# Attention weights transposed on VectorE and moved within SBUF, in place of TensorE transposes

## The diff under test

The attention weights are normalised in place in `probs`. VectorE transposes them by 32x32 squares in one instruction per graph (128x1536 fp32) into `turned`, and SyncE then issues 16 transfers per graph from SBUF to SBUF, each of 32 partitions with 1536 bytes, which put the squares where they belong in `attn_t`. The 12 TensorE transposes of attention per graph and the three copies of their results by ScalarE are gone, and attending comes one step later. The bias of V moves from VectorE to GpSimd, behind a copy of the V product out of PSUM by ScalarE. The two PSUM banks that held transposed attention join the two for products, so that these are used in a ring of four. The order of the operations in a step is new on every engine, and the rings of `x_in` and `v_rows` are longer. The rest of the diff writes the same loops without the outer count of bodies.

```diff
...
-USES = ["av", "qk0", "o", "qk1", "h_t", "qk2", "v"]
+SQUARE = 32
+
+BANKS = 4
+
+
+
+USES = ["av", "h_t", "qk0", "o", "qk1", "qk2", "v"]
+
+AHEAD = {"av": -3, "h_t": 4, "o": -3, "v": 2}
...
-        attn = sb("attn", [2, HEADS, nodes])
-        attn_t = sb("attn_t", [2, HEADS, nodes])
+
+
+        turned = sb("turned", [2, squares, HEADS, SQUARE])
+        attn_t = sb("attn_t", [2, squares, HEADS, SQUARE])
...
-        ps_attn = [ctx.enter_context(nc.psum_tensor(f"ps_attn{n}", [128, 512], F32)) for n in range(2)]
-        ps_turn = [ctx.enter_context(nc.psum_tensor(f"ps_turn{n}", [128, 512], F32)) for n in range(2)]
+        ps_turn = [ctx.enter_context(nc.psum_tensor(f"ps_turn{n}", [128, 512], F32))
+                   for n in range(BANKS)]
...
+            def move(graph):
+                b = graph % 2
+                sp.wait_ge(s_turned, graph + 1)
+
+                wait(sp, s_av, graph - 1)
+                for i in range(squares):
+                    for j in range(squares):
+                        sp.dma_start(attn_t[j * SQUARE:(j + 1) * SQUARE, b, i, :, :],
+                                     turned[i * SQUARE:(i + 1) * SQUARE, b, j, :, :]).then_inc(s_moved[b], DMA)
...
+            def step(s):
+                if there(s + 3):
+                    load_adj(s + 3)
+                if there(s - 3):
+                    store(s - 3)
+                if there(s + 10):
+                    load_x(s + 10)
+                if there(s - 1):
+                    move(s - 1)
...
+            def normalise(graph):
+                pool.wait_ge(s_factor, graph + 1)
                 b = graph % 2
                 for t in range(tiles):
                     of = slice(t * quads, (t + 1) * quads)
                     nc.gpsimd.tensor_tensor(
-                        attn[:, b, of, :], probs[:, b, of, :],
+                        probs[:, b, of, :], probs[:, b, of, :],
                         factor[:, b, of].unsqueeze(2).to_broadcast([128, quads, nodes]),
                         ALU.mult).then_inc(s_attn, 1)
 
-            def step(body, s):
-                if there(body, s + 5):
-                    scale_of_h(body, s + 5)
-                elif there(body, s + 4):
-                    wait_for_h(body, s + 4)
-                if not there(body, s + 5) and there(body, s - 1):
-                    add_bo(body, s - 1)
-                if there(body, s + 4):
-                    make_h(body, s + 4)
-                if there(body, s + 5):
-                    root_of_h(body, s + 5)
-                if there(body, s - 1):
-                    normalise(body, s - 1)
-                    if there(body, s + 5):
-                        add_bo(body, s - 1)
+            def bias_v(graph):
+                if graph == 0:
+                    pool.wait_ge(s_bv, DMA)
+                pool.wait_ge(s_v_raw, graph + 1)
+                nc.gpsimd.tensor_tensor(v_rows[:, graph % V_RING, :], v_rows[:, graph % V_RING, :],
+                                        bv_rows[:], ALU.add).then_inc(s_v_out, 1)
+
+            def step(s):
+                if there(s - 1):
+                    normalise(s - 1)
+                if there(s + 6):
+                    scale_of_h(s + 6)
+                if there(s + 5):
+                    make_h(s + 5)
+                if there(s + 6):
+                    root_of_h(s + 6)
+                if there(s - 2):
+                    add_bo(s - 2)
+                if there(s + 1):
+                    bias_v(s + 1)
...
+                before = turn(s, name) - BANKS
+                while before >= turn(-4, USES[0]):
                     step, n = before // len(USES), USES[before % len(USES)]
-                    if made(body, step, n):
+                    if made(step, n):
                         if n == "av":
-                            pe.wait_ge(s_o_lo, count(body, step - 2, 1, 1))
+                            pe.wait_ge(s_o_lo, step + AHEAD[n] + 1)
                         elif n == "o":
-                            pe.wait_ge(s_out, count(body, step - 2, 1, 1))
+                            pe.wait_ge(s_out, step + AHEAD[n] + 1)
                         elif n == "h_t":
-                            pe.wait_ge(s_h_lo, count(body, step + 4, 1, 1))
+                            pe.wait_ge(s_h_lo, step + AHEAD[n] + 1)
                         elif n == "v":
-                            pe.wait_ge(s_v_out, count(body, step + 2, 1, 1))
+                            pe.wait_ge(s_v_raw, step + AHEAD[n] + 1)
                         else:
-                            pe.wait_ge(s_qk_out, count(body, step + PAIR, tiles, int(n[-1]) + 1))
+                            pe.wait_ge(s_qk_out, tiles * (step + PAIR) + int(n[-1]) + 1)
                         break
-                    before -= 2
+                    before -= BANKS
                 return in_bank(s, name)
...
-            def transpose_attn(body, graph, t):
-                n = graph * tiles + t
-                pe.wait_ge(s_attn, count(body, graph, tiles, t + 1))
-
-                wait(pe, s_attn_t_out, count(body, graph, tiles, t - 1))
-                for j in range(quads):
-                    last = nc.tensor.transpose(ps_attn[n % 2][:, j * nodes:(j + 1) * nodes],
-                                               attn[:, graph % 2, t * quads + j, :], identity[:])
-                last.then_inc(s_attn_t, 1)
-
-            def attend(body, s):
-                graph = s - 2
-                ps = bank(body, s, "av")
-                pe.wait_ge(s_attn_t_out, count(body, graph + 1, tiles))
-                pe.wait_ge(s_v_out, count(body, graph, 1, 1))
+            def attend(s):
+                graph = s + AHEAD["av"]
+                ps = bank(s, "av")
+                pe.wait_ge(s_moved[graph % 2], DMA * moves * (graph // 2 + 1))
+                pe.wait_ge(s_v_out, graph + 1)
                 for t in range(tiles):
                     for j in range(quads):
                         c = (t * quads + j) * head
                         last = nc.tensor.matmul(ps[j * head:(j + 1) * head, t * nodes:(t + 1) * nodes],
-                                                v_rows[:, graph % RING, c:c + head],
-                                                attn_t[:, graph % 2, t * quads + j, :],
+                                                v_rows[:, graph % V_RING, c:c + head],
+                                                attn_t[:, graph % 2, :, t * quads + j, :],
                                                 start=True, stop=True)
                 last.then_inc(s_av, 1)
...
+            def step(s):
+                pair_ahead = there(first_of(s) + PAIR)
+                if there(s - 3):
+                    attend(s)
+                if there(s):
+                    make_scores(s)
+                if there(s + 4):
+                    transpose_h(s)
                 if pair_ahead:
-                    project_qk(body, s, 0)
-                if there(body, s - 2):
-                    project_out(body, s)
+                    project_qk(s, 0)
+                if there(s - 3):
+                    project_out(s)
                 if pair_ahead:
-                    project_qk(body, s, 1)
-                if there(body, s + 4):
-                    transpose_h(body, s)
-                if there(body, s - 1):
-                    transpose_attn(body, s - 1, 0)
-                if pair_ahead:
-                    project_qk(body, s, 2)
-                if there(body, s - 1):
-                    transpose_attn(body, s - 1, 1)
-                    transpose_attn(body, s - 1, 2)
-                if there(body, s + 2):
-                    project_v(body, s)
+                    project_qk(s, 1)
+                    project_qk(s, 2)
+                if there(s + 2):
+                    project_v(s)
...
-            def copy_attn_t(body, graph, t):
-                n = graph * tiles + t
-                act.wait_ge(s_attn_t, count(body, graph, tiles, t + 1))
-
-                wait(act, s_av, count(body, graph - 1))
-                nc.scalar.activation(attn_t[:, graph % 2, t * quads:(t + 1) * quads, :],
-                                     ps_attn[n % 2][:].rearrange("p (j n) -> p j n", j=quads),
-                                     ACT.Copy).then_inc(s_attn_t_out, 1)
-
-            def exponentials(body, graph, places):
+            def copy_v(s):
+
+                graph = s - 1 + AHEAD["v"]
+                act.wait_ge(s_v, graph + 1)
+                wait(act, s_av, graph - V_RING + 1)
+                nc.scalar.activation(v_rows[:, graph % V_RING, :], in_bank(s - 1, "v")[:, 0:width],
+                                     ACT.Copy).then_inc(s_v_raw, 1)
+
+            def exponentials(graph, places):
                 b = graph % 2
                 for place in places:
                     h = EXP_ORDER[place]
                     if place == 0:
 
-                        wait(act, s_attn, count(body, graph - 1, tiles))
```

(225 more changed lines are left out.)

231 lines of the change are left out of this document (91 added, 140 removed).

## What the kernel has to compute

```python
h = jnp.maximum(_layernorm(x, axis=-1), 0.0)
q = (h @ Wq.T).reshape(B, N, 12, 32)
k = (h @ Wk.T).reshape(B, N, 12, 32)
v = (h @ Wv.T + bv).reshape(B, N, 12, 32)
a = jnp.einsum('bnhd,bmhd->bhnm', q, k) * 384 ** (-0.5) + adj[:, None, :, :]
pad_mask = jnp.all(a == 0, axis=-1)
a = jnp.where(pad_mask[..., None], -jnp.inf, a)
a = jnp.nan_to_num(jax.nn.softmax(a, axis=-1))
o = jnp.einsum('bhnm,bmhd->bnhd', a, v).reshape(B, N, 384)
return x + o @ Wo.T + bo
```

## Where the time went without the edit

| what | busy us | share of the span |
|---|---|---|
| PE (TensorE matmul) | 1277.4 | 98% |
| DVE (VectorE) | 922.1 | 71% |
| ACT (ScalarE) | 1054.5 | 81% |
| POOL (GpSimd) | 707.7 | 54% |
| DMA queue q1, share of the 16 engines | | 15.0% |
| exponential, ACT L502, 128x128, 1536 times | 597.8 | 395 ns each |
| bias of the scores, DVE L619, 128x128, 1536 times | 336.7 | 283 ns each |
| copy of transposed attention, ACT L488, 128x512, 384 times | 214.9 | 597 ns each |
| normalise, POOL L268, 128x512, 384 times | 389.3 | 1042 ns each |

### Its profile

The page is one execution under the profiler, slowest core; times in us unless marked ns, Lnnn a source line. Parts: engine busy times, 40 slices in busy tenths (PEclk is TensorE's granted clock), DMA queues, the critical chain, the costliest instruction groups (busy, mean ns, idle before and its releaser), DMA issues.

```text
span 1304.7 us, 40843 instructions
## 1 busy us (share of the span) xinstructions
PE 1277.4 (98%) x13824; PEld 1198.8 (92%) x13824; DVE 922.1 (71%) x4228; ACT 1054.5 (81%) x4101; POOL 707.7 (54%) x1033
## 2 busy tenths in 40 slices
PE   5999999999999999999999999999999999999996
PEld 5899999999999999999999999999999999999995
DVE  4777777777777777777777777777777777777764
ACT  3888888888888888888888888888888887888885
POOL 3555555555555555555555555555555555655643
PEclk9999999999999999999999999999999999999998
DMA  4111111111111111111111111111111111111100
GB/s 141 32 52 44 50 53 44 44 56 47 44 50 52 45 50 52 44 44 58 45 44 51 52 44 50 52 45 44 58 45 44 51 52 44 50 52 44 39 29 26
DMA packets 57389, 64.10 MB, mean 49 GB/s; under 512 B 6240, under 2 KB 57184, under 8 KB 57184
## 3 DMA queue, kind: packets, MB, share of 16 engines
q1 hardware_dynamic: 57184, 61.50, 15.0%
HBM read 36.31 MB, written 25.17 MB: 47 GB/s over the span
## 4 chain that ended last, share of the span: by engine, by line
PE 97%; ACT 1%; DVE 1%; DMA 0%; issue 0%; SPq 0%; ACTq 0%; DVEq 0%
PE ps_turn L337 65%; PE ps_attn L399 13%; PE ps_scores L386 9%; PE ps_turn L411 8%; PE ps_turn L350 3%; ACT probs L502 1%; DMA w_q<-in_L_gnn_Wq 0%; ACT qk_t L478 0%; DVE scores L619 0%; ACT attn_t L488 0%; DVE o_lo L649 0%; ACT o_hi L514 0%; DVE w_q_lo L573 0%; DVE w_k_lo L577 0%; SPq L181 0%
## 5 line engine op out<-in xcount | busy, mean ns | idle before, releaser
L502 ACT ACTIVATE probs<-scores,minus_max 128x128 f32<-128x128 f32 x1536 | 597.8, 395 | 18.1 <-DVE minus_max L619 6.8
L268 POOL TENSOR_TENSOR attn<-probs,factor 128x512 f32<-128x512 f32 x384 | 389.3, 1042 | 242.4 <-DVE factor L642 242.4
L619 DVE CUSTOM_DVE_ANT_0 scores<-ps_scores,adj_in 128x128 f32<-128x128 f32 x1536 | 336.7, 283 | 1.3 <-issue 0.7
L478 ACT ACTIVATE qk_t<-ps_turn 128x256 f32<-128x256 f32 x384 | 145.6, 379 | 187.3 <-PE ps_turn L337 172.3
L502 ACT ACTIVATION_READ_ACCUMULATOR probs<-scores,minus_max 128x1 f32 x1536 | 296.9, 193 | 0.0
L628 DVE TENSOR_REDUCE max_abs<-scores 128x12 f32<-128x1536 f32 x128 | 224.3, 1752 | 4.2
L488 ACT ACTIVATE attn_t<-ps_attn 128x512 f32<-128x512 f32 x384 | 214.9, 597 | 4.7 <-PE ps_attn L399 4.5
L230 POOL TENSOR_TENSOR var_eps<-mean_var,eps_column 128x1 f32<-128x1 f32 x128 | 26.5, 207 | 344.1 <-DVE mean_var L592 344.1
L399 PE MATMUL ps_attn<-identity,attn 128*128 128x128 f32 x1536 | 210.2, 273 | 1.9 <-ACT attn_t L488 1.6
L598 DVE SCALAR_TENSOR_TENSOR h_lo<-ps_turn,h_hi 128x384 fp32r<-128x384 f32 x128 | 71.4, 558 | 177.9 <-ACT h_hi L469 177.9
L337 PE MATMUL ps_turn<-h_hi,w_q_hi 128*128 128x256 f32 x576 | 175.4, 305 | 5.8 <-DVE h_lo L598 4.3
(11 more groups left out here) (51 smaller groups left out, 2728.7 us busy)
## 6 DMA issues: line engine op xcount, KB each, us to landing
x_in<-in_x SPq DMA_DIRECT2D x128, 192.0 KB, 2.4
out_rows_dram<-out_rows SPq DMA_DIRECT2D x128, 192.0 KB, 1.9
adj_in<-in_adj SPq DMA_DIRECT2D x128, 64.0 KB, 2.2
w_q<-in_L_gnn_Wq SPq DMA_DIRECT2D x1, 576.0 KB, 5.0
w_k<-in_L_gnn_Wk SPq DMA_DIRECT2D x1, 576.0 KB, 6.8
w_v<-in_L_gnn_Wv SPq DMA_DIRECT2D x1, 576.0 KB, 7.8
w_o<-in_L_gnn_Wo SPq DMA_DIRECT2D x1, 576.0 KB, 7.8
bv_rows<-in_L_gnn_bv SPq DMA_DIRECT2D x1, 192.0 KB, 8.1
```

The source lines that it names most:

```text
L268: nc.gpsimd.tensor_tensor(attn[:, b, of, :], probs[:, b, of, :], factor[:, b, of].unsqueeze(2).to_broadcast([128, quads, nodes]), ALU.mult ...
L478: nc.scalar.activation(qk_t[:, first // PAIR % 2, tile, :, :], in_bank(s, f"qk{n}")[:, 0:PAIR * nodes].rearrange("p (g n) -> p g n", g=PAI ...
L502: last = nc.scalar.activation(probs[:, b, h, :], scores[:, b, h // quads, h % quads, :], ACT.Exp, scale=-1.0, bias=minus_max[:, b, h // qu ...
L619: last = nc.vector.tensor_tensor_reduce(out=scores[:, graph % 2, t, j, :], in0=ps_scores[j][:, t * nodes:(t + 1) * nodes], in1=adj_in[:, p ...
```

## Measured

Slower: a run takes 23.9% more time than it did.

The changed kernel takes 1620.1 us, the median of 4 runs (1619.67 to 1620.57), against 1307.1 us before in the same comparison: a ratio of 1.239, with a 95% interval of 1.237 to 1.241. It is slower by 313 us. One graph takes 12.2 us in place of 9.88.

What follows compares the result with a forecast made beforehand. TensorE bounds the kernel before at 9.88 us per graph; without transposes 8.57 remains, but a VectorE-ScalarE loop needs 8.7, so 8.8 was expected: 1307 - 138 + 6 (longer drain) = 1175 us, range 1145 to 1250.

Steps and rivals of the forecast that it cites:

- the price of an issue: SyncE's queue: 16 moves at the store's 0.34 us take 5.4 us per graph, 7.0 of 8.8 with others, hidden.
- the 8.8 us forecast: Whole pipeline: expected time per graph after the change, instead of 9.88 us.
- The rival: SyncE's queue: closely following issues at 0.92 us, 16 taking 14.7 us per graph, kernel some 2090 us; chance of slower 0.15.
- their 1.31 us per graph: TensorE: taking the attention transposes off its path saves 0.44 + 0.87 = 1.31 us per graph, leaving 8.57.
- VectorE's transpose: VectorE: transpose of 128x1536 priced like the reduce, 1.75 us; at twice that, VectorE's 10.1 us sets the pace, about 1345 us.
- ScalarE, GpSimd and VectorE kept up: Other engines have room: 8.2, 5.5 and 7.2 us per graph before; VectorE rises to 8.4, almost TensorE's new time.
- a loop through VectorE and ScalarE: From one graph's last exponential: VectorE about 2.8 us, then ScalarE's exponentials and copies about 5.9 us, 8.7 us per graph.

## Afterwards

### Why the prediction was wrong: sixteen issues cost 10.6 us of SyncE's queue per graph, not 5.4

The prediction gave 1175 us (1145 to 1250) for a kernel that takes 1620.1 us, and a chance of 0.83 that it would be faster.

**The main cause.** SyncE's queue sets the pace of the changed kernel. Per graph it issues 16 moves in 10.59 us and three loads and stores in 1.6 us, 12.26 us with gaps of at most 0.1 us, where TensorE needed 9.88 us before. That this alone makes the 1620 us is shown from both sides. The kernel before, with 16 moves per graph added that nothing reads, took 1618.3 us. The changed kernel with four moves of 128 partitions in place of 16 of 32, which leaves the squares in their old partitions (so that its results are wrong) but moves the same bytes, took 1132.8 us, a ratio of 0.867 to the kernel before (0.865 to 0.869).

**The step that failed: the price of an issue.** The prediction counted the issues on SyncE's queue, which was the right sum to make, but priced each move at the 0.34 us of one store to HBM and got 7.0 us per graph with the others. That store stood alone, with an idle queue before it. Three things were wrong with the price. An issue that follows another at once takes longer: the same loads and stores went from 0.33 and 0.34 us to 0.43 us in the changed kernel. An issue with both ends in SBUF takes longer again, 0.59 us as the median. And between issues there are 0.04 us, and now and then a longer issue (up to 2.6 us; why is open), so that 16 average 0.66 us. At the price of loads the 16 would only just have cost nothing against the kernel before: with 16 more loads of the same shape per graph it took 1306.8 us, no change, but its queue went round in 9.69 us per graph. That is more than the 8.8 us forecast. An estimate from it for the changed kernel, not tested by a run, is 9.69 x 128 + 51 us, about 1290 us, with the 51 us that it spends beyond 128 x 12.26: the forecast of 1175 us would have failed without the extra cost of moves within SBUF too.

**The rival was the right one, with the wrong size.** The prediction named the queue of SyncE as the strongest way to a slower kernel, but at 0.92 us per issue and 2090 us, read from one load behind another, and so the case looked remote. What would have decided it is the bound: with 1.6 us of other issues and TensorE at 9.88 us, any price above (9.88 - 1.6)/16 = 0.52 us per move makes the kernel slower. The rows at hand were 0.34 and 0.92 us, on either side of it, and a chance of 0.15 was too small for that. The 0.92 us was also misread: it is one instance of a load whose median in the kernel before is 0.432 us (least/median/most of 128, in ns):

```profile
L186 SPq DMA_DIRECT2D adj_in<-in_adj x128: 327/432/1129, 5.3 to 1248.9; - x128
```

With that median and the gap of 0.04 us, 16 issues and the 1.6 us of the others make 9.2 us: above the 8.8 us forecast, so that the queue would have set the pace, and below the 9.88 us before. That the kernel came out slower rests on the 0.59 us of moves within SBUF, and no row of the kernel before had such a move. The 1.6 us of the other issues was itself the sum of 0.34, 0.33 and 0.92 us in one graph; with the median load it was 1.1 us before, and it came to 1.6 us in the changed kernel for another reason, the slower issues behind others.

**What was right.** TensorE bounded the kernel before, and the transposes were worth their 1.31 us per graph: with four wide moves the pace was 8.49 us, near 9.88 - 1.31 = 8.57. VectorE's transpose took 1.77 us, against 1.75 taken from the reduce over as many elements. ScalarE, GpSimd and VectorE kept up, VectorE at 98.67 of 102 us in that run.

**What was sized wrong without effect on the sign.** The prediction expected a loop through VectorE and ScalarE to set 8.7 us and took 8.8 us per graph. With four wide moves the chain between 600 and 640 us was TensorE alone, at 8.49 us. The loop did not bind, and the kernel without the 16 issues was better than forecast: 1132.8 us against 1175.

**What it was not.** Not the bytes: with half of them in each of the 16 moves the kernel took 1625.5 us, and the DMA engines were 37.4% busy. Not the partitions that follow each other: in an order that changes them at every move it took 1624.6 us. Not something behind both queues: with 4 of the 16 issues on ScalarE it took 1309.7 us, where SyncE's queue went round in 9.8 us per graph on average (its 1536 moves began between 44.1 and 1296.9 us), and ScalarE's share of the issues was on the chain as well. Not TensorE's clock either: its mean granted clock was 0.92 between 600 and 702 us, but it was idle for 24 us of these 102, waiting for the moves.

**What no run shows.** No kernel that puts the squares in their places was faster than the one before: the best of them is the one with 4 issues on ScalarE, at 1309.7 us beside 1306.7. Whether fewer moves can do the whole work was not tried.

### What to carry to other kernels

A DMA queue is an engine with a busy time of its own: count the issues of one period of the pipeline, price them with rows in which they follow each other closely and have the same ends, and compare the sum with the pace that you forecast, as for any other engine. Where the sum is near it, fewer and wider transfers are worth more than transfers of fewer bytes, and another queue can share the issues if its engine has the time. A page that shows no engine full, and long idle time before one consumer put down to "issue", says: look at the timeline of the queue that feeds this consumer.

### What the runs showed of the hardware

- A move within SBUF holds SyncE's queue for the same time whatever it carries: 0.591 us as the median for 32 partitions with 24 KB and with 48 KB, 0.602 us for 128 partitions with 192 KB. The ends count: a load of 32 partitions with 48 KB from HBM takes 0.422 us. Why the move is dearer was not tried.
- What stands directly ahead in the queue counts too. Loads and stores that took 0.33 and 0.34 us behind a pause take 0.43 us behind another load or store. The load of `adj`, always 64 KB, takes 0.432 us as the median in the kernel before, behind the load of `x`, 0.422 us behind 16 loads, and 0.580 us in the changed kernel, behind 16 moves within SBUF.
- ScalarE pays about the same for a move (0.616 us). In one graph it stood idle for 3.98 us before an exponential, with three issues of 3.77 us in total in that time.
- The 24 score products took 0.88 us (624.26) where TensorE had idled for 2.15 us before the attending, and the granted clock was 1.00, 2.4 GHz. They took 1.60 us (612.05) in the graph where it had idled for 3.73 us, and there the granted clock was 0.50, 1.2 GHz, from 612.00 to 613.70 us. The attending just before these, from 611.18 us, still took 0.87 us; after 4.28 us of idling it took 1.51 us (636.25), at a granted clock of 0.50. The mean over 102 us was 0.92, and 1.00 in the same stretch of the run with four wide moves, in which TensorE did not idle.
